# Order of scores and value products on TensorE in a two-pass attention

## What was changed

TensorE's order of issue in the second pass changes. Before, for pair j it issued both halves of the scores of pair j + 1 and then the value products of both heads of pair j. After, it issues one half of the scores of pair j + 1, the products of pair j's first head, the other half of the scores, and the products of the second head. The instructions and their semaphores are the same.

```diff
-                        def scores(j):
-
-                            for half in range(2):
-                                n = 4 * j + 2 * half
-                                if n >= 2:
-                                    pe.wait_ge(exp_done, 2 * QH * b + n - 1)
-                                for i in range(2):
...
+                        def scores(j, half):
+
+                            n = 4 * j + 2 * half
+                            if n >= 2:
+                                pe.wait_ge(exp_done, 2 * QH * b + n - 1)
+                            for i in range(2):
...
-                        scores(0)
+                        scores(0, 0)
+                        scores(0, 1)
                         for j in range(PAIR):
-                            if j + 1 < PAIR:
-                                scores(j + 1)
-                            weigh(2 * j)
-                            weigh(2 * j + 1)
+                            for half in range(2):
+                                if j + 1 < PAIR:
+                                    scores(j + 1, half)
+                                weigh(2 * j + half)
```

More of the change, by code:

```diff
@@ L1933, in _ @@
                         pe.wait_ge(negmax_moved, 32 * b + 32)
-                        def scores(j):
-                            for half in range(2):
-                                n = 4 * j + 2 * half
-                                if n >= 2:
-                                    pe.wait_ge(exp_done, 2 * QH * b + n - 1)
-                                for i in range(2):
[L1942 to L1949, removed]
+                        def scores(j, half):
[3 more added lines that the diff above has]
+                            for i in range(2):
+                                kt = 2 * half + i
+                                for odd in range(2):
+                                    h = 2 * j + odd
+                                    r = rows_of(h, ROWS + 1)
+                                    m = pe.matmul(pX[(n + odd) % 3][:, i, :], kT[r, h // 4, kt * P:(kt + 1) * P],
+                                                  qT[r, h // 2, :], start=True, stop=True)
+                                    if i == 1:
+                                        m.then_inc(sT_ready, 1)
                         def weigh(h):
```

## What the kernel has to compute

```python
def _L3_xattn_ref(q, k, v):          # q: 4 x 512 x 512, k and v: ctx_512, 4 x 512 x 128
    QH, KVH = (32, 8)
    D = E // QH                      # 16
    qh = q.reshape(b, s, KVH, G, D).transpose(0, 2, 3, 1, 4)
    kh = k.reshape(b, s, KVH, D).transpose(0, 2, 1, 3)
    vh = v.reshape(b, s, KVH, D).transpose(0, 2, 1, 3)
    scores = jnp.einsum('bkgsd,bktd->bkgst', qh, kh) * scale
    attn = jax.nn.softmax(scores, axis=-1) / DROPOUT      # DROPOUT = 1.0
    out = jnp.einsum('bkgst,bktd->bkgsd', attn, vh)
    return out.transpose(0, 3, 1, 2, 4).reshape(b, s, E)
...
x = x + _L3_xattn_ref(_layernorm(x, axis=-1), ctx_512, ctx_512)
```

## Baseline

| what | value |
| --- | --- |
| time, median of 3 runs | 3102.72 us (3100.92 to 3105.26) |
| profiled execution: its own time, its span | 3110.93 us, 3108.9 us |
| stretch 2120 to 2220 us, within the second pass of batch 0: PE, DVE, ACT busy | 73.07, 85.30, 59.64 us of 100 |
| granted TensorE clock in that stretch | 0.50 of full speed |
| L1981, exponentials, 256 in all: mean, idle before | 1021 ns, 111.9 us, on PE |
| L2005, subtractions, 128 in all: mean, idle before | 2287 ns, 69.8 us, on ACT |
| L1946, scores, 512 in all: idle before | 88.5 us, 75.5 of it on ACT |
| L104, first value products of a triple, 2048 in all: idle before | 6.1 us, on DVE |

### Profiler output for the unedited kernel

One profiled execution on the slowest core, in us unless ns is written; L12 is line 12 of the kernel. 1 busy time (PEld: TensorE's weight loads), 2 busy tenths in 40 slices (PEclk: granted clock), 3 DMA queues, 4 the chain that ended last, 5 costly groups with the idle time before them and its releaser, 6 DMA issues. The chain is left out here.

```text
span 3108.9 us, 44303 instructions
## 1 busy us (share of the span) xinstructions
PE 2033.1 (65%) x13980; PEld 927.2 (30%) x13988; DVE 2221.4 (71%) x3654; ACT 1303.1 (42%) x1850; POOL 811.6 (26%) x1042
## 2 busy tenths in 40 slices
PE   5338589999999999900253367767547845764775
PEld 2213244444444444400121111213321422242143
DVE  4668589999989998967656411388758857775876
ACT  3112256565555655500011000266437635643763
POOL 0037355565556565423000100200020010002000
PEclk7569699999999999955576677855565566557556
DMA  2110355555542232175100210000000000000000
GB/s 86 43 35 1 86 170 168 175 166 172 160 137 84 78 84 68 51 257 196 54 0 0 108 49 0 0 1 2 1 15 1 3 15 0 2 2 15 1 2 15
DMA packets 150774, 194.60 MB, mean 63 GB/s; under 512 B 34050, under 2 KB 111746, under 8 KB 147936
## 3 DMA queue, kind: packets, MB, share of 16 engines
q1 hardware_dynamic: 94756, 133.47, 13.1%
q0 software_dynamic: 38976, 50.83, 5.8%
q10 hardware_dynamic: 16896, 8.39, 1.0%
HBM read 192.02 MB, written 67.44 MB: 83 GB/s over the span
## 5 line engine op out<-in xcount | busy, mean ns | idle before, releaser
L104 PE MATMUL moeU<-hT_hi,wup_hi 128*128 128x512 f16 x768 | 296.6, 386 | 63.9 <-DVE wdn_lo L661 53.5
L2005 DVE TENSOR_TENSOR probs_lo<-probs 128x2048 f16<-128x2048 f32 x128 | 287.2, 2287 | 69.8 <-ACT probs L1981 69.8
L106 PE MATMUL moeU<-hT_hi,wup_lo 128*128 128x512 f16 x768 | 295.4, 385 | 0.0
L1981 ACT ACTIVATE probs<-pX 128x1024 f32<-128x1024 f32 x256 | 248.2, 1021 | 111.9 <-PE pX L1946 111.9
L964 POOL DMA_INDIRECT hT_lo<-h_rows,gather_at x224 | 241.4, 1078 | 202.3 <-POOL gather_at L961 162.9
L976 POOL DMA_INDIRECT choice_rows<-hT_lo,scatter_at x224 | 240.3, 1073 | 193.0 <-ACT hT_lo L921 130.9
L891 ACT ACTIVATE hT_hi<-moeS 128x512 f16<-128x512 f32 x224 | 133.6, 596 | 337.7 <-PE moeS L849 335.9
L105 PE MATMUL moeU<-hT_hi,wup_hi 128*128 128x512 f16 x672 | 257.6, 383 | 0.0
L740 DVE MAX8 sim_top<-dn_t 128x8 f32<-128x512 f32 x320 | 220.2, 688 | 21.8
L1867 PE MATMUL pS<-kT,qT 48*128 48x512 f16 x512 | 204.0, 598 | 48.3 <-DVE maxes L1893 37.7
L1883 ACT ACTIVATE s<-pS 128x1024 f16<-128x1024 f32 x224 | 208.3, 1077 | 44.5 <-PE pS L1867 44.5
(11 more groups left out here) (376 smaller groups left out, 4514.9 us busy)
## 6 DMA issues: line engine op xcount, KB each, us to landing
choice<-choice_rows SPq DMA_DIRECT2D x16, 1536.0 KB, 8.3
wup_f<-in_L_ffn_wg_dram SPq DMA_DIRECT2D x56, 384.0 KB
wup_f<-in_L_ffn_wu_dram SPq DMA_DIRECT2D x56, 384.0 KB
wdn_f<-in_L_ffn_wd_dram SPq DMA_DIRECT2D x56, 256.0 KB
wdn_f<-in_L_ffn_wd_dram SPq DMA_DIRECT2D x112, 128.0 KB
factor<-in_L_ffn_factors_dram ACTq DMA_DIRECT2D x32, 256.0 KB, 9.0
d_w<-in_L_ffn_d_w_dram SPq DMA_DIRECT2D x2, 4096.0 KB
xres<-in_x_dram SPq DMA_DIRECT2D x4, 1024.0 KB
```

Of the source, the lines that this page charges most:

```text
L104: pe.matmul(out, lhs_hi, rhs_hi, start=first, stop=False)
L106: return pe.matmul(out, lhs_lo, rhs_hi, start=False, stop=last)
L1981: act.activation(probs[(2 * j + odd) % 4][:, 2 * half:2 * half + 2, :], pX[n % 3][:], ACT.Exp, scale=DH ** -0.5).then_inc(exp_done, 1)
L2005: dve.tensor_tensor(probs_lo[h % 4][:], probs[h % 4][:], probs_top[h % 4], ALU.subtract)\
```

## Expected

No engine is full in the second attention pass; a ring of waits sets its pace. Start loss 1.4 + 13 x 0.04 = 1.9 us per pass, four passes 8 us: 3110 us predicted, range 3102 to 3118.

## Measured

The kernel now needs 1.1% more time.

The changed kernel took 3137.76 us (median; 3135.98 to 3139.25), the kernel before 3103.99 us beside it: 1.0108 times as long, 95% interval 1.009 to 1.0125. That is 34 us slower, where 3110 us, 6 us slower, was forecast.

The account below looks back on a forecast made before the run.

Parts of the forecast that it names:

- the direction: Whole kernel after the change: slower, at 3110 us; chances slower 0.50, within 0.2% 0.38, faster 0.12.
- the ring: Second attention pass, waits from subtraction to subtraction: new period 5.81 us a pair, 0.04 us more than the old 5.77.
- the start of the pass: First two periods of each second pass: 10.20 us before at VectorE's pace, 11.62 after, so 1.4 us lost.
- one price for all heads: TensorE's value products in the second pass: 1.33 us a head, from 2.66 us for two heads.
- the 0.06 us from subtraction to products: Second pass: TensorE starts a head's value products 0.06 us after VectorE's subtraction for it ends.
- a ready subtraction: First head's subtraction done before its products: VectorE's work sets the pace, 49 us less, 3054 us; chance of faster 0.12.
- The granted clock: Whole kernel: stays at 0.50 of full speed, since the work per period is the same.

## Review

### Why the prediction had the direction right and the size wrong

**Main cause.** The change put a head's value products into TensorE's wait for an exponential, 1.11 us a pair, but these products need VectorE's subtraction, which ends later. TensorE works in order, so it now waits 1.1 to 1.3 us there and holds the rest of the scores back (at head 6 they start at 2140.33, behind the last product at 2140.23). The wait was exchanged, not removed (75.5 us on exponentials before, 82.3 us on subtractions after); with the value addresses fixed, where this exchange and a few small terms are all that is left, a pass took 88.25 us against 85.26 before, 12 us more in four. The larger part is the exposed start behind the new wait, because eight address instructions in every second pair can no longer run ahead: it added 0.7 to 0.8 us to that pair, 5.54 us to a pass (93.79 against 88.25), 22 us in four. The period went from 5.77 us to 6.55 and more and 5.85 by turns; four passes together lost 34 us.

**Right: the ring.** The forecast said that the new period would be subtraction, start, products, second scores, exponential: 5.81 us. In the pairs that do not open a group of four heads it was 5.85 (2.29 + 0.06 + 1.38 + 1.07 + 1.06 = 5.86). The ring was confirmed by its longest link: with the subtraction cut by 1.07 us, both periods fell by 1.07 us in the new order, and the one period of the old order did not move (5.78 against 5.77).

**Right: the start of the pass.** The forecast charged 1.4 us per pass for the first two periods. With the value addresses fixed they took 11.70 us (2116.80 to 2128.50) against 10.20: 1.5. In the changed kernel itself they took 12.40, since the first pair opens a group.

**Wrong: one price for all heads.** The step that failed is the 1.33 us that the forecast put into the ring for a head's products, every head alike, and the 0.06 us from subtraction to products. Both were read where the products came without a wait, right behind scores, or from a head that does not open a group. Behind the new wait a head that opens a group of four started 0.15 us after the subtraction (2130.05 + 2.29 to 2132.49) and took 1.99 us: 0.70 more than 0.06 + 1.38. Eight groups in four passes make 22 us. The forecast had no term for the eight instructions that set value addresses there. With constant value addresses in the new order the kernel took 3118.06 us instead of 3137.76, so the runs give some 20 us to this term; in the old order the same edit changed nothing (3103.82 against 3102.22 us). The traces show the same: in the old order seven of the eight address instructions start while 0.97 us of scores run, and the products of the new group follow 0.03 us apart; behind the wait in the new order the same instructions, 0.12 us apart, spread the products by up to 0.19 us.

**Small misses.** Even outside these groups a head's products took 1.38 us and not 1.33. The 1.33 was half of two heads in a row; now scores follow each head, and they start 0.1 us after the last product (2140.23 to 2140.33), where the next product would start 0.03 us after it. That is what the additional switches cost. With fixed addresses the period was 5.85 and 5.93, not 5.81. Over thirteen periods that is 76.55 us (2128.50 to 2205.05) against the 75.5 that 5.81 gives: 1 us per pass, 4 in all. With fixed addresses the kernel took 3118.06 us, 8 us over the forecast and at the upper end of its range; the 4 us that these terms do not give lie within the spread of its runs (3113.87 to 3122.2). So the mechanism that was forecast was there and cost 12 us by the traces, where 8 were forecast; the direction was not luck.

**The other side.** The forecast named a ready subtraction as the way to a faster kernel, at 3054 us, where VectorE's work would set the pace. With the subtraction halved on both sides the new order took 3064.92 us and the old one 3093.49: there the work put into the gap is nearly ready when TensorE reaches it, and the order wins 29 us in spite of the addresses. The wait that is left is this one:

```profile
2138.79 0.19 PE L104 MATMUL pO<-values_hi,probs 128*128 x1 [0.20 <-DVE probs_lo L2005]
```

The 3054 us themselves were not tested, since VectorE's work was halved too. The granted clock did not enter: it was 0.50 of full speed before and after. That it stays because the work per period is the same is not shown; with the subtraction halved, in the new order, the same products and scores ran in 5.48 and 4.78 us a pair (2127.06 to 2137.32), at 0.50 too. This is a long period of the changed kernel (us, then busy time of PE, PEld, DVE, ACT, POOL, the granted clock, DMA share and GB/s):

```profile
2130.00:2136.60 6.60, 5.43 (x113) 3.55 (x110) 5.51 (x5) 3.92 (x6) 0.00 (x0) 0.50 0.01 2
```

### What to carry to other kernels

Before work is moved into a wait of an in-order engine, ask when that work's own operand is ready, and add up the new ring of waits around all engines; if the operand comes later than what was waited for, the move only exchanges the wait (here 75.5 us on exponentials for 82.3 us on subtractions). Price what follows a wait from a place in the trace where it also follows one: here address instructions cost nothing while TensorE had 0.97 us of scores to run, and showed behind a wait that ended last. Constant addresses took that price away (3118.06 instead of 3137.76 us), for a copy of the values per loop turn (two instructions of 0.64 us on GpSimd), which cost nothing that can be measured (3103.82 against 3102.22 us in the old order).

### What the runs showed of the hardware

Eight address instructions of TensorE cost 0.6 us when products of 17 columns stand right behind them (1.99 against 1.38 us for 48 products), and nothing that can be measured when 0.97 us of scores stand ahead of them (3103.82 us without them, 3102.22 with them). In the rows of heads 8 and 4 they last 32 to 51 ns each, but start some 0.12 us apart in both orders (2146.2 to 2147.0 beside the scores, 2132.4 to 2133.3 between the products), so by an estimate from these rows eight of them need 8 x 0.12 = 0.96 us, about as long as these scores ran. Products of 17 columns otherwise start 0.027 us apart (the 48 of head 6 from 2138.95 to 2140.23, 1.28 us over 47 steps).
